# Wide cross attention in a twelve-layer kernel: where its first values, keys and turned heads are made

## What was changed

Six value pieces are multiplied before the layer starts: piece 0 inside the last steps of the masked attention, 4 behind it, 1 and 5 behind the quantized projection, 2 behind the grouped attention and 3 behind the projection of the layer after that. Their context pieces have loads of their own, and the loads of the query and own-key weights come behind four of them in the queue. The squares of the five roped heads of batch 0 are made by ACT from PSUM, into buffers that no two heads share. The front's five keys use the PSUM banks 6, 7, 4, 5, 6, the squares of its keys have two buffers, and the order of work in the front is new on PE, ACT and DVE. In the first unit ACT copies the transposed key of piece 4 ahead of the exponent.

```diff
+            if t == 34:
+                pe.wait_ge(*self.at("reduced", 64))
+                wide.value(pe, 0, 0)
             if t >= 3:
                 u = t - 3
...
     EIGHT_AT = 18
+    FIRST_VALUES = (0, 4, 1, 5, 2, 3)
+    KEY_BANKS = (6, 7, 4, 5, 6)
 
...
         self.heads = [[k.prob[:, 512 * n:512 * n + 512] for n in range(5)],
                       [(w2[:, 3072:3584], flat(k.qwrow)[:, 0:512])[n % 2] for n in range(5)]]
-        self.turned = [[k.prob[:, 2560 + 512 * (n % 2):3072 + 512 * (n % 2)] for n in range(5)], [flat((k.att, k.attT)[n % 2]) for n in range(5)]]
+        self.turned = [[k.prob[:, 2560 + 512 * n:3072 + 512 * n] for n in range(3)] + [flat(k.att), flat(k.attT)], [flat((k.att, k.attT)[n % 2]) for n in range(5)]]
         self.aT = w2[:, 0:2048]
         self.att = flat(k.xn)[:, 0:256].rearrange("p (s n) -> p s n", s=2)
...
+    def load(self, sp, dram, b, i, slot):
+        sp.dma_start(self.stage[:, slot], dram["ctxT"][b].rearrange("p (c m) -> p c m", c=DC)[:, :, 512 * i:512 * i + 512]
+                     ).then_inc(self.k.s(f"w_stage{slot}"), 16)
+
+    def first_sync(self, sp, dram):
+        s = self.k.s
+        sp.wait_ge(s("a_reduced"), 128 + 64)
+        self.load(sp, dram, 0, 0, 0)
+        self.load(sp, dram, 0, 1, 1)
+        sp.wait_ge(s("w_v"), 2)
+        self.load(sp, dram, 0, 2, 0)
+        sp.wait_ge(s("w_v"), 4)
+        self.load(sp, dram, 0, 3, 1)
...
     def sync(self, sp, dram):
-        s = self.k.s
+        s, early = self.k.s, len(self.FIRST_VALUES)
         for g in range(self.GROUPS):
             b, _, i = self.place(g)
-            if g >= 2:
+            if g < 2:
+                sp.wait_ge(s("w_v"), early - 1 + g)
+            else:
                 sp.wait_ge(s("w_k"), g - 1)
-                sp.wait_ge(s("w_v"), g - 1)
-            sp.dma_start(self.stage[:, g % 2], dram["ctxT"][b].rearrange("p (c m) -> p c m", c=DC)[:, :, 512 * i:512 * i + 512]
-                         ).then_inc(s(f"w_stage{g % 2}"), 16)
+                if g - 2 >= early:
+                    sp.wait_ge(s("w_v"), g - 1)
+            self.load(sp, dram, b, i, g % 2)
             if g == self.FRONT + 8:
...
                 act.wait_ge(k.s("w_rope"), 5 * b + r - 1)
-        act.copy(to, k.ps[:, bank, :]).then_inc(k.s("w_heads"), 1)
+        last = act.copy(to, k.ps[:, bank, :])
+        if b == 0 and name != "v":
+            last = act.activation(self.turned[0][self.ROPED.index(name)], k.ps[:, bank, :], ACT.Square)
+        last.then_inc(k.s("w_heads"), 1)
...
     def rope(self, dve, o, b, n):
         k, s = self.k, self.k.s
         h, t = self.heads[b][n], self.turned[b][n]
         dve.wait_ge(s("w_heads"), 6 * b + self.MADE.index(self.ROPED[n]) + 1)
-        if n >= 2:
+        if b == 1 and n >= 2:
             dve.wait_ge(s("w_tq"), 5 * b + n - 1)
         h3, t3 = (v.rearrange("p (h d) -> p h d", h=4) for v in (h, t))
         h4, t4 = (v.rearrange("p (h a d) -> p h a d", h=4, a=2) for v in (h, t))
-        o.step(dve.tensor_tensor(t, h, h, ALU.mult))
+        if b == 1:
+            o.step(dve.tensor_tensor(t, h, h, ALU.mult))
         o.step(dve.tensor_reduce(self.ssq_q[:, 4 * n - 4:4 * n] if n else self.ssq_k, t3, AX.X, ALU.add))
         if n == 0:
...
     def value(self, pe, g, bank):
-        k, (b, h, _) = self.k, self.place(g)
-        pe.wait_ge(k.s(f"w_stage{g % 2}"), 16 * (g // 2 + 1))
+        k, (b, h, i) = self.k, self.place(g)
+        if g in self.FIRST_VALUES:
+            slot, loads = i % 2, i // 2 + 1
+            pe.wait_ge(k.s("wide_ctx_in"), 16)
+        else:
+            slot, loads = g % 2, g // 2 + 3
+        pe.wait_ge(k.s(f"w_stage{slot}"), 16 * loads)
         for t in range(4):
             for c in range(DC):
-                last = pe.matmul(k.ps[:, bank, t * P:(t + 1) * P], self.stage[:, g % 2, c, t * P:(t + 1) * P],
+                last = pe.matmul(k.ps[:, bank, t * P:(t + 1) * P], self.stage[:, slot, c, t * P:(t + 1) * P],
                                  self.ctx("wv_ctx", DC)[:, c, h * DH:(h + 1) * DH], start=(c == 0), stop=(c == 1))
         last.then_inc(k.s("w_v"), 1)
 
...
+    def squared(self, g):
+        return self.sq[g % 2 if g < self.FRONT else 0]
+
     def square(self, act, g, bank):
         k, s = self.k, self.k.s
         act.wait_ge(s("w_k"), g + 1)
-        if g >= 1:
+        if g >= self.FRONT:
             act.wait_ge(s("w_ssq"), g)
-        act.activation(self.sq, k.ps[:, bank, :], ACT.Square).then_inc(s("w_sq"), 1)
+        elif g >= 2:
+            act.wait_ge(s("w_ssq"), g - 1)
...
         dve.wait_ge(s("w_sq"), g + 1)
         if g >= 2:
             dve.wait_ge(s("w_rs"), g - 1)
-        dve.tensor_reduce(self.ssq[:, g % 2], self.sq.rearrange("p (t d) -> p t d", t=4), AX.X, ALU.add).then_inc(s("w_ssq"), 1)
+        dve.tensor_reduce(self.ssq[:, g % 2], self.squared(g).rearrange("p (t d) -> p t d", t=4), AX.X, ALU.add).then_inc(s("w_ssq"), 1)
 
     def scales(self, pool, o, g):
...
     def key_bank(self, g):
-        return 6 + g % 2 if g < self.FRONT else 6
+        return self.KEY_BANKS[g] if g < self.FRONT else 6
 
     def front_tensor(self, pe):
         k, s, F = self.k, self.k.s, self.FRONT
         pe.wait_ge(s("xT"), turned_norms(9))
         pe.wait_ge(s("wide_in"), 32)
         pe.wait_ge(s("wide_ctx_in"), 16)
+        pe.wait_ge(s("w_v_sb"), len(self.FIRST_VALUES))
         for n, bank in enumerate((4, 0, 5, 1, 2, 3)):
             self.project(pe, 0, n, bank)
-        for g in range(F):
-            if g >= 2:
-                pe.wait_ge(s("w_kn"), g - 1)
-            self.key(pe, g, self.key_bank(g))
-            pe.wait_ge(s("w_heads"), 3)
-            if g >= 1:
-                pe.wait_ge(s("w_v_sb"), g)
-            self.value(pe, g, 5)
-            if g == 0:
-                pe.wait_ge(s("w_heads"), 4)
-                self.turn_heads(pe, 0, 0, 0)
-                self.turn_heads(pe, 0, 1, 1)
-            else:
-                if g >= 2:
-                    pe.wait_ge(s("w_kt"), g - 1)
-                self.turn_keys(pe, g - 1, 4)
-            if g in (1, 2):
-                pe.wait_ge(s("w_heads"), 4 + g)
-                self.turn_heads(pe, 0, g + 1, g + 1)
-            if g == 3:
-                pe.wait_ge(s("w_q"), 1)
-                self.turn_heads(pe, 0, 4, 0)
+        self.key(pe, 0, 6)
+        self.key(pe, 1, 7)
+        pe.wait_ge(s("w_heads"), 2)
+        self.turn_heads(pe, 0, 0, 0)
+        pe.wait_ge(s("w_heads"), 4)
+        self.turn_heads(pe, 0, 1, 1)
+        self.key(pe, 2, 4)
+        self.key(pe, 3, 5)
+        pe.wait_ge(s("w_heads"), 6)
+        self.turn_heads(pe, 0, 2, 2)
+        self.turn_keys(pe, 0, 3)
+        self.key(pe, 4, 6)
+        self.turn_keys(pe, 1, 7)
+        pe.wait_ge(s("w_q"), 1)
+        self.turn_heads(pe, 0, 3, 0)
+        self.turn_keys(pe, 2, 4)
+        pe.wait_ge(s("w_q"), 2)
+        self.turn_heads(pe, 0, 4, 1)
+        self.turn_keys(pe, 3, 5)
 
...
-            pe.wait_ge(s("w_v_sb"), g)
-        self.value(pe, g, 5)
+        if g not in self.FIRST_VALUES:
+            self.value(pe, g, 5)
         pe.wait_ge(s("w_kt"), g)
         if u < 6:
             self.project(pe, 1, u, 6)
         k, s, F = self.k, self.k.s, self.FRONT
         for n, bank in enumerate((4, 0, 5, 1, 2, 3)):
             self.copy_heads(act, 0, n, bank)
-        for g in range(F):
-            self.square(act, g, self.key_bank(g))
-            self.copy_value(act, g, 5)
-            if g == 0:
-                self.copy_turned(act, 0, 0, 0)
-                self.copy_turned(act, 0, 1, 1)
-            else:
-                self.copy_keys(act, g - 1, 4)
-            if g in (1, 2):
-                self.copy_turned(act, 0, g + 1, g + 1)
-            if g == 3:
-                self.copy_turned(act, 0, 4, 0)
+        self.square(act, 0, 6)
+        self.square(act, 1, 7)
+        self.copy_turned(act, 0, 0, 0)
+        self.copy_turned(act, 0, 1, 1)
+        self.square(act, 2, 4)
+        self.square(act, 3, 5)
+        self.copy_turned(act, 0, 2, 2)
+        self.copy_keys(act, 0, 3)
+        self.square(act, 4, 6)
+        self.copy_keys(act, 1, 7)
+        self.copy_turned(act, 0, 3, 0)
+        self.copy_keys(act, 2, 4)
+        self.copy_turned(act, 0, 4, 1)
+        self.copy_keys(act, 3, 5)
         for u in range(self.UNITS + 1):
             b, j = divmod(u, QH)
             if u >= 1:
                 self.copy_prob(act.copy, act, u - 1, 0, "c3_copied_act")
                 self.copy_prob(act.copy, act, u - 1, 1, "c3_copied_act")
+            if u == 0:
+                self.copy_keys(act, F - 1, 6)
             if u < self.UNITS:
                 act.wait_ge(s("c3_max"), u + 1)
                 if u >= 2:
             if u >= 2:
                 self.copy_output(act, u - 2, P)
             g = u + F
-            if g - 1 < self.GROUPS:
+            if u >= 1 and g - 1 < self.GROUPS:
                 self.copy_keys(act, g - 1, 6)
```

(59 more changed lines are left out.)

## The program it belongs to

```python
def _L3_xattn_ref(x, h_ctx_kv, wq, wk, wv, wo, wk_ctx, wv_ctx, q_norm_w, k_norm_w):
    HIDDEN = 256
    NUM_HEADS = 16
    NUM_KV_HEADS = 4
    HEAD_DIM = 128
    ROPE_THETA = 10000.0
    EPS = 1e-06

    def rms_norm(x, w, eps=EPS):
        var = jnp.mean(jnp.square(x), axis=-1, keepdims=True)
        return x * jax.lax.rsqrt(var + eps) * w

    def rope_cache(L, head_dim, theta, dtype):
        inv_freq = 1.0 / theta ** (jnp.arange(0, head_dim, 2, dtype=jnp.float32) / head_dim)
        t = jnp.arange(L, dtype=jnp.float32)
        freqs = jnp.outer(t, inv_freq)
        emb = jnp.concatenate([freqs, freqs], -1)
        cos = jnp.cos(emb).astype(dtype)[None, :, None, :]
        sin = jnp.sin(emb).astype(dtype)[None, :, None, :]
        return (cos, sin)

    def rotate_half(x):
        x1, x2 = jnp.split(x, 2, axis=-1)
        return jnp.concatenate([-x2, x1], axis=-1)
    B, L, _ = x.shape
    T = h_ctx_kv.shape[1]
    rep = NUM_HEADS // NUM_KV_HEADS
    q = (x @ wq).reshape(B, L, NUM_HEADS, HEAD_DIM)
    k = (x @ wk).reshape(B, L, NUM_KV_HEADS, HEAD_DIM)
    v = (x @ wv).reshape(B, L, NUM_KV_HEADS, HEAD_DIM)
    q = rms_norm(q, q_norm_w)
    k = rms_norm(k, k_norm_w)
    k_ctx = (h_ctx_kv @ wk_ctx).reshape(B, T, NUM_KV_HEADS, HEAD_DIM)
    v_ctx = (h_ctx_kv @ wv_ctx).reshape(B, T, NUM_KV_HEADS, HEAD_DIM)
    k_ctx = rms_norm(k_ctx, k_norm_w)
    cos, sin = rope_cache(L, HEAD_DIM, ROPE_THETA, x.dtype)
    q = q * cos + rotate_half(q) * sin
    k = k * cos + rotate_half(k) * sin
    k_full = jnp.concatenate([k_ctx, k], axis=1)
    v_full = jnp.concatenate([v_ctx, v], axis=1)
    k_full = jnp.repeat(k_full, rep, axis=2)
    v_full = jnpp_repeat = jnp.repeat(v_full, rep, axis=2)
    i = jnp.arange(L)[:, None]
    j = jnp.arange(L)[None, :]
    causal = jnp.where(j > i, -jnp.inf, 0.0).astype(x.dtype)
    mask = jnp.concatenate([jnp.zeros((L, T), x.dtype), causal], axis=1)
    scale = 1.0 / np.sqrt(HEAD_DIM)
    scores = jnp.einsum('blhd,bmhd->bhlm', q, k_full) * scale + mask
    probs = jax.nn.softmax(scores, axis=-1)
    out = jnp.einsum('bhlm,bmhd->blhd', probs, v_full)
    out = out.reshape(B, L, NUM_HEADS * HEAD_DIM)
    return out @ wo

...
x = x + _L3_xattn_ref(_layernorm(x, axis=-1), ctx_2048, ...)
```

## Baseline

| what | value |
|---|---|
| median of 3 runs | 1213.25 us (1211.75 to 1214.31) |
| profiled execution, its own time | 1214.64 us |
| profiled execution, span of the profile | 1212.8 us |
| PE busy | 1096.0 us, 90% of the span |
| DVE busy | 655.0 us, 54% |
| ACT busy | 548.4 us, 45% |
| POOL busy | 223.0 us, 18% |
| chain that ended last | PE 83%, DVE 10%, ACT 3%, issue 2%, DMA 1% |
| front: from the first projection to the first score matmul | 649.62 to 692.78 us |

### Its profile

The page is one execution under the profiler, slowest core; times in us unless marked ns, Lnnn a source line. Parts: engine busy times, 40 slices in busy tenths (PEclk is TensorE's granted clock), DMA queues, the critical chain, the costliest instruction groups (busy, mean ns, idle before and its releaser), DMA issues.

```text
span 1212.8 us, 22806 instructions
## 1 busy us (share of the span) xinstructions
PE 1096.0 (90%) x9168; PEld 834.8 (69%) x9168; DVE 655.0 (54%) x1308; ACT 548.4 (45%) x987; POOL 223.0 (18%) x344
## 2 busy tenths in 40 slices
PE   6888989989999869999787889999999999999885
PEld 2655668865666536777554767788888888887763
DVE  3645252247777267888534644654444445555357
ACT  2132222225666348888553234444444344444365
POOL 4500068002122000000010310011000133222031
PEclk9998999997999889999887899999999999999998
DMA  9611247444663460000200210131111112100000
GB/s 386 264 54 64 82 158 240 156 139 113 181 169 86 162 222 36 2 2 2 113 28 1 87 35 20 35 105 53 36 36 36 52 53 72 60 18 10 1 1 10
DMA packets 38101, 102.46 MB, mean 84 GB/s; under 512 B 4080, under 2 KB 12656, under 8 KB 36336
## 3 DMA queue, kind: packets, MB, share of 16 engines
q1 hardware_dynamic: 33808, 88.91, 22.0%
q0 software_dynamic: 2752, 9.44, 2.5%
q10 hardware_dynamic: 1440, 2.70, 0.6%
HBM read 85.83 MB, written 15.20 MB: 83 GB/s over the span
## 4 chain that ended last, share of the span: by engine, by line
PE 83%; DVE 10%; ACT 3%; issue 2%; DMA 1%; POOL 0%; DVEq 0%; SPq 0%; ACTq 0%; POOLq 0%
PE ps L2161 10%; PE ps L2110 9%; PE ps L433 8%; PE ps L1743 5%; PE ps L1391 5%; PE ps L2144 5%; PE ps L2006 5%; PE ps L2015 4%; PE ps L426 4%; PE ps L488 3%; PE ps L1734 3%; PE ps L1540 3%; PE ps L1076 2%; PE ps L1551 2%; DVE st L1669 2%
## 5 line engine op out<-in xcount | busy, mean ns | idle before, releaser
L2161 PE MATMUL ps<-vv,probT 128*128 128x128 f32 x1024 | 135.3, 275 | 0.2 <-ACT probT L2226 0.2
L2161 PEld LDWEIGHTS ps<-vv,probT 128*128 128x128 f32 x1024 | 124.4, 192 | 0.5 <-ACT probT L2226 0.5
L2226 ACT COPY probT<-ps 128x512 f32<-128x512 f32 (+1 forms) x96 | 45.7, 477 | 121.8 <-PE ps L2144 118.2
L1669 DVE TENSOR_REDUCE st<-ps 128x1 f32<-128x512 f32 x128 | 83.5, 687 | 27.7 <-PE ps L1540 21.5
L2260 ACT ACTIVATE prob<-ps,st,small 128x1024 f32<-128x1024 f32 x64 | 79.9, 1254 | 31.0 <-DVE st L2305 31.0
L2144 PE MATMUL ps<-const,prob 128*128 128x128 f32 x544 | 85.6, 273 | 0.0
L2048 DVE TENSOR_REDUCE small<-vv 128x4 f32<-128x512 f32 x32 | 21.9, 685 | 116.9 <-ACT vv L2031 116.9
L433 PE MATMUL ps<-xT,big 128*128 128x256 f32 x352 | 79.4, 380 | 1.4 <-ACT big L1100 0.7
L1616 ACT ACTIVATE prob<-ps 128x1024 f32<-128x1024 f32 x64 | 65.7, 1029 | 29.0 <-PE ps L1551 27.4
L152 POOL TENSOR_SCALAR small<-small 128x4 f32<-128x4 f32 (+1 forms) x38 | 7.8, 206 | 380.4 <-DVE small L2048 261.1
L2144 PEld LDWEIGHTS ps<-const,prob 128*128 128x128 f32 x544 | 64.2, 141 | 16.7 <-issue 16.4
(11 more groups left out here) (442 smaller groups left out, 2215.5 us busy)
## 6 DMA issues: line engine op xcount, KB each, us to landing
big<-blocks_in SPq DMA_DIRECT2D x22, 768.0 KB, 4.3
big<-ctxT_in SPq DMA_DIRECT2D x32, 512.0 KB, 4.1
key_parts<-w POOLq DMA_DIRECT2D x16, 384.0 KB, 3.4
kt<-key_parts SPq DMA_DIRECT2D x32, 192.0 KB, 3.3
vv<-ctx_in SPq DMA_DIRECT2D x2, 2176.0 KB, 28.7
vv<-early_values SPq DMA_DIRECT2D x4, 1088.0 KB, 12.8
kt<-ctxT_in SPq DMA_DIRECT2D x2, 2048.0 KB, 14.7
kt<-key_parts SPq DMA_DIRECT2D x32, 128.0 KB, 3.1
```

The costliest lines, as they stand in the source:

```text
L1669: dve.tensor_reduce(self.mx[:, u % 2, n:n + 1], k.ps[:, n % 2, :], AX.X, ALU.max).then_inc(s("reduced"), 1)
L2161: last = pe.matmul(k.ps[:, 7, 0:P], k.probT[:, ch * P:ch * P + P], v, start=(ch == 0), stop=(ch == MC))
L2226: copy(k.probT[:, lo:hi], k.ps[:, 5 + t % 2, 0:hi - lo]).then_inc(s(copied), 1)
```

## Expected

Ahead of the first scores the kernel was taken to be bound in turns by PE's keys and values and DVE's chain of ropes and normalizations. Sum: -13.5 - 3.5 + 1.9 = -15.1 us, so 1198 us, range 1192 to 1204.5.

## Timing with the edit

New time over old: 0.9836, so faster.

The changed kernel took 1193.47 us, the median of 4 runs (1191.79 to 1195.49), beside 1212.5 us for the kernel before (4 runs, 1209.35 to 1214.31). The ratio is 0.9836, with a 95% interval from 0.9811 to 0.9861, so 19 us less.

The account below looks back on a forecast made before the run.

Parts of the forecast that it names:

- The front, forecast 13.5 us less: Ahead of the first score matmul: VectorE's chain leads, without five squares and the 3.88 us wait; first scores 13.5 us earlier.
- needs only its projections, keys and transposes: In the front, TensorE's only work until rope 4 and the normalizations of keys 2 and 3 end near 677.6 us.
- The first unit, forecast 3.5 us less: In the first unit the sixth value goes and the key copy comes ahead of a 2.59 us exponent: about 3.5 us less.
- The cost of the early values, forecast 1.9 us: In the layers in front: piece 0 adds 0.9 us, pieces 1 and 5 add 1.0 us, the others nothing.
- the clock, whose gain and loss the forecast counted as even: Work in TensorE's waits may give about 2 us back in the projections behind; the first scores may lose as much.
- The loss that I set against it: In the first scores: a TensorE that waits for VectorE near 675 us may lose as much as the clock's 2 us.

## Review

### Why the prediction was right in its direction, and where its sum was off

The forecast was 1198 us with a range from 1192 to 1204.5; 1193.47 us were measured, inside it. The saving was 19 us and not 15.1.

**The main cause.** The kernel got faster mainly because VectorE, whose chain of ropes and normalizations leads to the first scores, waits less for the other engines and has less to do. From its first step to its last normalization ahead of the first scores this chain took 34.6 us before and takes 23.8 us now: the waits in it fell from 9.8 to 2.8 us, and five squares, 3.6 us, moved to ScalarE. With the chain the time from the end of the six projections to the first scores fell from 30.54 to 18.37 us, 12.2 us less, of which 10.8 us are the chain and the rest lies at its two ends. The first unit went from 15.16 to 10.86 us, 4.3 us less, by the place of one copy. The work that left TensorE doesn't give this by itself: with the early values kept and the front's old order, banks and buffers put back, the waits in VectorE's chain were still 8.9 us, these two stretches took 27.34 and 17.10 us, together only 1.3 us less than before, and the whole kernel 1206.79 us. So 15.2 of the 16.5 us in these two stretches come when the new order, with its banks, its buffers and the squares on ScalarE, is laid over the early values; 2.0 of these 15.2 us only make good a lower clock in the first unit of that kernel, where the key ran in 3.78 us and not, as before and now, in 2.05.

The reverse, the new order with the values still made in the front, was not run. An estimate from the trace of the changed kernel says that it needs the early values: TensorE is at work for 13.9 us of its 18.37 us between projections and first scores, and five values of 1.79 us more would make 22.8 us without any wait. So at most 7.7 of the 12.2 us could have come without them.

**The front, forecast 13.5 us less.** The forecast took the front to be as long as VectorE's chain without the five squares and without a wait of 3.88 us for a shared buffer, and gave that chain 23.6 us, where 23.8 us were measured. Its steps without any wait come to 20.9 us, and the other 2.8 us are waits that the forecast doesn't name, so the close hit is in part luck. From the first projection to the first scores the time fell from 43.16 to 28.94 us, 14.2 us. That is close, but 2.05 us of it are the projections at a higher clock (12.62 to 10.57 us), which the term did not hold, so the term proper is 12.2 us. With the squares back on VectorE and the shared buffers, the front took 3.76 us more, and the chain 4.3 us. The remaining part of the front's gain over the kernel with early values alone, 5.2 us, belongs to the order, the banks and the two buffers for key squares together; these were not taken apart.

**What VectorE waited for, a step that was missed.** I took it that TensorE "needs only its projections, keys and transposes". It also needs the context pieces, and two staging slots let the third and fourth load start only when the first and second key are done. TensorE waited 1.41 and 0.79 us for them, and VectorE 1.73 us for a square behind them. With two more buffers for these loads VectorE's 1.73 us were gone and its chain was 1.5 us shorter.

**The first unit, forecast 3.5 us less.** It became 4.3 us. With only the copy of the key put back behind the exponent, the unit took 15.09 us, as before the change: TensorE waited 4.51 us for the copy, and not 0.78, and then ran a projection mostly at half clock, 3.46 us and not 1.98. The whole gain is the copy's place. That a value left the unit, which I had counted in, gave nothing, since TensorE had made it while it waited.

**The cost of the early values, forecast 1.9 us, and the clock, whose gain and loss the forecast counted as even.** This is the step that failed by size. Against the kernel before, the layers in front and the projections were 5.3 us shorter. The piece inside the masked attention did cost 0.8 us, near the 0.9 us that I gave it. The pieces behind the quantized projection, which I charged with 1.0 us, cost nothing by the transposes that follow them. Sixteen matmuls of the grouped attention went from 5.47 to 3.69 us, eight of the next layer from 3.78 to 1.99 us, and the projections from 12.62 to 10.57 us, all with the granted clock at 1.00 where it had been 0.50 to 0.83: 5.6 us back where I had put 2. The loss that I set against it, in the first scores, did not come; they took 3.70 us before and after. With the early values as mere extra work, whose results were overwritten, the kernel before was faster by 4 us (ratio 0.9969, 0.9948 to 0.9991), which shows that the gain needs no use of the values. In the profiles of six kernels with early values the layers in front and the projections were 3.3 to 5.6 us shorter than before, so this term is not steady. Put together: 12.2 + 4.3 + 5.3 is 21.8 us. In the two profiles, before and changed, the rest of the span behind these stretches is 0.9 us longer and the masked attention starts 1.8 us later, in code that the change doesn't touch, which leaves the 19.1 us between the spans; the medians differ by 19 us.

### What to carry to other kernels

When two engines hand work to each other, place every step of both on a time line before counting work: nine microseconds taken from the engine that waits gave 3.2 us by themselves, and one copy moved ahead of an exponent gave 4.2 us. Work taken away can still be what makes room for a better order, so try the two together. Include the loads and their slots in that line. Work for TensorE that is put in its waits can make the matmuls behind it faster: here six pieces of extra work, with results thrown away, made the kernel 4 us faster. So a small exposed cost is no reason to leave it out, but the granted clock of the stretch behind has to be read each time.

### What the runs showed of the hardware that was not expected

The clock's gift is not steady. Six kernels had the same early values in the same waits; in four of them the wide layer's projections took 10.57 us, in two 12.23 and 12.26 us, though in all six the projection of the layer before, at full clock with 1.99 us, had started 6.84 or 6.85 us ahead of them, with the last early value behind it. In the kernel that threw the early work away, the grouped attention's output projection also ran at full clock, 1.99 us, where the changed kernel took 3.78 us. Code that no edit touches shows it as well. Windows of 60 to 130 us, first of the kernel with the squares back on VectorE and then of the one that threw the early work away, both on one chip:

```profile
60.00:130.00 70.00, 61.26 (x335) 38.09 (x334) 32.22 (x46) 19.47 (x31) 3.99 (x4) 0.88 0.16 62
```

```profile
60.00:130.00 70.00, 59.33 (x366) 36.46 (x364) 34.39 (x52) 21.05 (x35) 5.43 (x6) 1.00 0.18 70
```

At a granted clock of 0.88 the first ran 335 matmuls in these 70 us, at 1.00 the second 366. Together with other such stretches this moved the start of the masked attention by 6.3 us between the two profiles (465.06 and 458.74 us), a third of what the change is worth. What decides on which side a stretch falls, these runs don't show.
